# Two groups of node tiles instead of three in the prologue of an attention stage

### What is the reference?

```python
def _layernorm(x, axis=-1, eps=1e-05):
    m = jnp.mean(x, axis=axis, keepdims=True)
    v = jnp.var(x, axis=axis, keepdims=True)
    return (x - m) / jnp.sqrt(v + eps)

# end of the GAT: skip path, its own layer norm with gain and bias
out = out.reshape(n, HEADS * C) + gat_bias
out = out + x @ skip_W + skip_b
mu = out.mean(-1, keepdims=True)
var = ((out - mu) ** 2).mean(-1, keepdims=True)
gat = (out - mu) * jax.lax.rsqrt(var + EPS_LN) * ln_g + ln_b
x = _layernorm(x + gat, axis=-1)
# the attention
Q = x @ Wq; K = x @ Wk; V = x @ Wv
e = jnp.sum(Q[receiver] * K[sender], axis=-1) * d ** (-0.5)
m = jax.ops.segment_max(e, receiver, num_segments=num_nodes)
w = jnp.exp(e - m[receiver])
denom = jax.ops.segment_sum(w, receiver, num_segments=num_nodes)
numer = jax.ops.segment_sum(w[:, None] * V[sender], receiver, num_segments=num_nodes)
x = _layernorm(x + (numer / denom[:, None]) @ Wo, axis=-1)
```

### What was edited?

Both layer norms, the turns and the query projections go in two groups, of 12 and 13 tiles. The eight chunks of queries go as three and five; the fifth of the second group uses PSUM bank 4 again and waits until ScalarE has copied chunk 3 out of it. TensorE makes the first half of the scores of tile 0 right after the second turn is copied, then all five projections, then the second half. The end of the stage keeps its three groups, under the name ENDS.

```diff
-        GROUPS = ((0, 12), (12, 20), (20, 25))
-        CHUNKS = ((0, 1, 2), (3, 4, 5), (6, 7))
-        CHUNK_BANK = (0, 1, 2, 3, 4, 7, 4, 7)
+        GROUPS = ((0, 12), (12, 25))
+        ENDS = ((0, 12), (12, 20), (20, 25))
+        CHUNKS = ((0, 1, 2), (3, 4, 5, 6, 7))
+        CHUNK_BANK = (0, 1, 2, 4, 5, 6, 7, 4)
...
             def queries(n):
                 pe.wait_ge(xt_out, n + 1)
                 for b in CHUNKS[n]:
+                    if b == 7:
+                        pe.wait_ge(query_out, 4)
                     pe.matmul(ps[:, CHUNK_BANK[b], 0:CW], joint[:, 0], k.XT[:, b * CW:(b + 1) * CW], start=True, stop=True
...
             turn_x(0)
             queries(0)
             turn_x(1)
+            pe.wait_ge(query_out, 3)
+            pe.wait_ge(xt_out, NG)
+            score(0, 0, 0)
             queries(1)
-            turn_x(2)
-            pe.wait_ge(query_out, 4)
-            score(0, 0, 0)
-            pe.wait_ge(query_out, 6)
-            queries(2)
-            pe.wait_ge(xt_out, NG)
             score(0, 0, 1)
...
             take_turned(0, x_turned, xt_out)
             take_queries(0)
-            deviate(1, 2)
             take_turned(1, x_turned, xt_out)
             take_queries(1)
-            take_turned(2, x_turned, xt_out)
-            take_queries(2)
...
             add_skip(1)
             centre(0, 0)
             measure_norm(1)
-            add_skip(2)
             centre(0, 1)
-            measure_norm(2)
-            centre(0, 2)
             gain(0)
             measure_norm(0)
             gain(1)
             centre(1, 0)
             measure_norm(1)
-            gain(2)
             centre(1, 1)
             finish_norm(1)
-            measure_norm(2)
-            centre(1, 2)
-            finish_norm(2)
             lowest(0, 0, 0)
             lowest(0, 0, 1)
```

More of the change, by code:

```diff
@@ L1568, in _ @@
             pe.wait_ge(taken, NT * NPIECE + NPIECE)
-            for n in range(NG):
+            for n in range(len(ENDS)):
                 if n < 2:
@@ L1573, in _ @@
                     pe.wait_ge(last_by_act, n)
-                for t in range(*GROUPS[n]):
+                for t in range(*ENDS[n]):
                     b, c = tile_columns(t)
@@ L1610, in take_turned @@
             def take_turned(n, turned_by, out, before=0):
-                first, end = GROUPS[n]
+                first, end = (ENDS if before else GROUPS)[n]
                 act.wait_ge(turned_by, before + n + 1)
@@ L1673, in _ @@
             act.wait_ge(mean_ready, 2 * NG + 1)
-            for first, end in ((SHARE, GROUPS[1][1]), GROUPS[2]):
+            for first, end in ((SHARE, ENDS[1][1]), ENDS[2]):
                 for t in range(first, end):
@@ L1849, in last_tiles @@
                 last.then_inc(last_by_dve, 1)
-            last_tiles(*GROUPS[0])
+            last_tiles(*ENDS[0])
             dve.wait_ge(deg_turned, 1)
             dve.tensor_copy(inv_t[:], ps[0:NT, 7, 0:P]).then_inc(deg_copied, 1)
-            last_tiles(GROUPS[1][0], SHARE)
+            last_tiles(ENDS[1][0], SHARE)
             steps.step(dve.tensor_reduce(most_all[:], ps[0:1, 7, P:2 * P], AX_X, ALU.max))
```

### Where does the old version spend its time?

How to read it: one execution, slowest core, us unless ns; L and a number is a source line. 1 busy time by engine, 2 the same in 40 slices (tenths; PEclk the granted TensorE clock), 3 DMA queues, 4 the chain that set the end, 5 groups by cost and what they waited for, 6 DMA issues and landing times. The chain is left out here.

```text
span 2236.2 us, 43469 instructions
## 1 busy us (share of the span) xinstructions
PE 1847.5 (83%) x16094; PEld 1417.7 (63%) x16095; DVE 1760.9 (79%) x1845; ACT 1192.3 (53%) x2206; POOL 120.1 (5%) x225
## 2 busy tenths in 40 slices
PE   3466666699788888888889888885799999899997
PEld 2466666344467666666667666765588888755655
DVE  4999999100479999999999999995688888677376
ACT  1466666100476777667676777766566666500201
POOL 4000000000000000000000000000000000011010
PEclk9899999799999999999999999996899999999999
DMA  4599999999330444224441344215355555299194
GB/s 112 144 251 250 251 250 251 235 272 272 82 98 25 118 119 119 49 71 119 120 105 30 105 119 119 76 46 119 71 124 123 123 118 147 89 369 403 62 405 151
DMA packets 482577, 341.91 MB, mean 153 GB/s; under 512 B 322696, under 2 KB 474528, under 8 KB 475856
## 3 DMA queue, kind: packets, MB, share of 16 engines
q1 hardware_dynamic: 476864, 337.05, 54.4%
q10 hardware_dynamic: 4928, 2.20, 0.4%
q0 software_dynamic: 720, 1.77, 0.3%
HBM read 214.05 MB, written 126.94 MB: 152 GB/s over the span
## 5 line engine op out<-in xcount | busy, mean ns | idle before, releaser
L1029 ACT ACTIVATE exponentials<-gr_ps,att_cols 128x256 f32<-128x256 f32 (+1 forms) x1300 | 487.3, 487 | 183.3 <-PE gr_ps L884 181.4
L884 PE MATMUL gr_ps<-ident,gr_r 128*128 128x128 f32 (+1 forms) x2500 | 379.3, 292 | 68.9 <-DVE gr_r L1236 67.0
L884 PEld LDWEIGHTS gr_ps<-ident,gr_r 128*128 128x128 f32 (+1 forms) x2500 | 284.6, 148 | 150.5 <-issue 126.8
L917 PE MATMUL gr_ps<-exponentials,heads 128*33 128x128 f32 (+1 forms) x5000 | 357.0, 276 | 14.0 <-DVE exponentials L1242 14.0
L1242 DVE SCALAR_TENSOR_TENSOR exponentials<-exponentials,gr_count_t 128x3072 f32<-128x3072 f32 (+1 forms) x104 | 341.1, 3280 | 25.3 <-ACT exponentials L1029 24.5
L1203 DVE CUSTOM_DVE_ANT_0 gr_unread<-gr_src_rows,gr_closed 128x3125 bf16<-128x3125 f32 (+1 forms) x100 | 344.2, 3442 | 12.9 <-ACT gr_src_rows L1083 12.5
L518 PE MATMUL bm_ps<-bm_hot 128*100 128x100 bf16 (+1 forms) x3168 | 222.7, 226 | 120.0 <-DVE bm_hot L476 120.0
L917 PEld LDWEIGHTS gr_ps<-exponentials,heads 128*33 128x33 f32 x5000 | 249.7, 112 | 78.2 <-issue 51.3
L518 PEld LDWEIGHTS bm_ps<-bm_hot 128*100 128x100 bf16 x3168 | 206.1, 125 | 136.6 <-DVE bm_hot L476 136.6
L552 ACT ACTIVATE bm_stage<-bm_ps 96x800 f32<-96x800 f32 x264 | 205.9, 829 | 137.8 <-PE bm_ps L518 136.9
L476 DVE TENSOR_TENSOR bm_hot<-bm_hot,near 128x2400 bf16<-128x2400 bf16 x132 | 185.8, 1408 | 18.9
(11 more groups left out here) (316 smaller groups left out, 2006.4 us busy)
## 6 DMA issues: line engine op xcount, KB each, us to landing
adjacency<-bm_stage SPq DMA_DIRECT2D x264, 300.0 KB, 3.3
count_pair<-adjacency SPq DMA_DIRECT2D x37, 1600.0 KB, 8.6
count_more<-count_by_source SPq DMA_DIRECT2D x30, 1600.0 KB, 8.3
count_by_source<-gr_count_t SPq DMA_DIRECT2D x12, 3200.0 KB, 17.2
gr_src_rows<-adjacency SPq DMA_DIRECT2D x20, 1600.0 KB, 15.0
count_pair<-count_by_source SPq DMA_DIRECT2D x20, 1600.0 KB, 8.3
count_more<-adjacency SPq DMA_DIRECT2D x13, 1600.0 KB, 8.4
gr_count_t<-adjacency SPq DMA_DIRECT2D x5, 1600.0 KB, 14.9
```

Of the source, the lines that this page charges most:

```text
L884: last = pe.transpose(ps[:, i % RINGS, c:c + n], r[0:n, slot(g, h) + j, s * P:(s + 1) * P], k.ident[0:n, 0:n])
L917: last = pe.matmul(ps[j * PAIR:j * PAIR + C + 1, 7, 0:rows(g)], heads[:, h, s, :], e[:, s, c:c + rows(g)], start=s == 0, stop=s == NT - 1, ...
L1029: last = act.activation(e[:, s, places(g, h)], ps[:, i % RINGS, c:c + w], ACT.Exp, bias=cols[:, h, s:s + 1])
```

### What were the times without the change?

| what | value |
|---|---|
| median of 3 runs | 2240.2 us (2238.01 to 2242.32) |
| time of the profiled execution | 2237.89 us |
| its span | 2236.2 us |
| mean granted clock of TensorE | 0.958 |
| busy: PE, DVE, ACT, POOL | 83%, 79%, 53%, 5% |
| part of the chain of waits named (L1985, last stage) | PE 9% |

### What did the forecast say?

A chain of DVE and ACT handing the norms to each other bounds the time, not one engine's rate. Gain 2.9 us earlier, 1.4 us given back, nearly nothing behind: -1.5 us, to 2238.7 us (2236.0 to 2241.8).

### Did it help?

About level: a run takes 0.16% less time than it did.

With the change the kernel takes 2235.69 us (median of 20 runs, 2231.94 to 2240.62) where the kernel before takes 2240.12 us (20 runs, 2235.37 to 2244.66). The ratio, which goes by the means (2236.33 and 2240.00 us) and not by the medians, is 0.9984, with a 95% interval of 0.9976 to 0.9991: about 3.6 us less, 2.0 to 5.4 us. The execution that was profiled took 2239.35 us with a span of 2237.6 us, so its span is not shorter than the 2236.2 us of the profiled execution before. A difference of 3 us can't be read from two spans; it has to be read inside the stretch that changed.

The account below looks back on a forecast made before the run.

Parts of the forecast that it names:

- First step: In the norms of the prologue: the second norm's gain of group 0 starts near 1557.1 instead of 1560.04, about 2.9 us earlier.
- The delay that it had for ACT's first scaling: First norm: added tiles in the second skip sum delay ACT's twelve-tile scaling by about 0.7 us, to 1551.6.
- Second step: Second norm: the second group's gain, two passes over 13 tiles instead of 8, costs 1.4 us more ahead of the centring.
- Third step: From TensorE's first turn to the second score half of tile 0: nearly nothing changes, the start stays 1.5 us earlier.
- the price of the projections: Five projections between the score halves of tile 0: 3.8 us, priced by four matmuls in 1.51 us.
- The strongest way to a slower kernel: TensorE's clock stays at 1.2 GHz until the second score half: some 8.5 us more, 2247.2 us; over 0.2% slower: 0.06.
- Everything behind the second score half moves with it: After the second score half of tile 0 starts: all later work shifts with that start, forecast 1.5 us earlier.

### Why was the prediction right, and which terms were mis-sized?

The forecast was 2238.7 us, 1.5 us faster than before, with 84% on a change within 0.2%. The kernel became 0.16% faster (ratio 0.9984, 0.9976 to 0.9991), some 3.6 us. The direction and the mechanism held; the size was too small, as 1.5 us lies below the 2.0 to 5.4 us of that interval. The median of 2235.69 us lies 0.3 us below the range of 2236.0 to 2241.8 us, and the ratio on the 2240.2 us that the forecast started from, 2236.6 us, is inside it.

**The main cause** is one exchange less between ACT and DVE in the first layer norm. In the three-group kernel DVE started the gain of the second norm only when the third group's root had come from ACT, behind ACT's scaling of eight tiles. From the second group's root to the third's, with the hand-over and that scaling in between, ACT took 3.91 us (1555.51 to 1559.42); with two groups this is gone, at the price of 0.66 us by which the first scaling starts later. With the first norm alone in two groups, TensorE's first turn came 3.19 us earlier after the first skip sum (27.40 us instead of 30.59), and that kernel was 0.9984 (0.9975 to 0.9993) of the time before, the same as the whole change. With the second norm alone in two groups the first turn came 1.32 us later, since the gain and bias pass over 13 tiles instead of 8 ahead of the centring that ScalarE waits for. With both, 28.75 us: 1.84 us earlier.

The gain of the first twelve tiles itself needs only ACT's scaling of these tiles, which ended at 1555.60 us in the kernel before. It started at 1560.04 because it stands behind the third group's centring in DVE's program. An earlier place in that program might bring as much without larger groups; no run tried it.

**First step, the start of the second norm's gain: right, a little small.** The forecast had 2.9 us earlier; the traces show 3.18 us (12.63 us after the first skip sum instead of 15.81). The delay that it had for ACT's first scaling, 0.7 us by the larger second skip sum, measured 0.66 us (7.31 us after the first skip sum instead of 6.65).

**Second step, the larger second group gives 1.4 us back: right.** In the centring of the second norm's first group, 23.68 us after the first skip sum instead of 25.52, only 1.84 us were left, so it gave back 1.34 us. So TensorE's first turn was 1.84 us earlier instead of 1.5.

**Third step, behind the first turn nothing changes: wrong by 0.62 us.** The forecast let the larger second group and the five projections between the two score halves take back all that the missing third turn frees. Most of the error is the price of the projections. Each leaves two matmul records, and the forecast had 0.38 us for each of the ten, which is the 1.51 us of a group of four divided by four. But those 1.51 us contain the end of the group's last matmul, which overlaps the next group. From start to start the ten took 3.36 us (1588.41 to 1591.77), not 3.8. The second turn with its copy took 3.27 us instead of 3.4, and the first score half 2.76 us instead of 2.85. That TensorE no longer waits for DVE's read of the first half (0.93 us before) came as forecast. With both norms in two groups and TensorE's turns, projections and order left alone, the stretch from TensorE's first turn to DVE's read of the second score half, less the first three projections, whose clock varies, stayed at 17.24 us (17.23 before). With TensorE's part of the change it was 16.61 us in both traces.

**The strongest way to a slower kernel didn't happen.** It had the low clock of 1.2 GHz last until the second score half. The granted clock was 0.50 (1.2 GHz) while the first projections began and 1.00 (2.4 GHz) from 1583 to 1592 us, before as after, and TensorE's pause of 1.69 us ahead of the first half didn't bring it down.

**Everything behind the second score half moves with it: right for the loop over the tiles, and for the rest only as far as the times can tell.** The loop over the tiles took 348.34 us in all four traces of the kernel before and of the change. With 21.1 us of added sums on DVE ahead of the gain, the kernel took 1.0077 (1.0062 to 1.0091) of the time before, 20.8 us more than with the change alone, give or take some 4 us.

**What stays open.** The traces account for 1.84 + 0.62 = 2.46 us, a ratio of 0.9989, inside both intervals measured for the change. The middle of the measurements is 3.4 to 3.6 us. The kernel with both norms in two groups and TensorE's part as before measured 0.9981 (0.9972 to 0.9990) where its trace shows 1.85 us, 0.9992. So about 1 us, or 2.4 us in that kernel, has no place in a trace. Noise alone may be the reason for the first; for the second the interval only just rules it out. The last stage is no explanation: in both traces of the change it was 2.1 to 2.5 us longer than in the two of the kernel before, and whether the change causes that is open too. The start of the prologue, which hangs on code that wasn't changed, varied by 3.55 us between two traces of one kernel, and this can't be averaged from so few.

### What carries over to other kernels?

Where two engines hand small groups to each other, count the exchanges on the path and see what stands in each engine's queue ahead of the short step that the other waits for: here a root of 0.3 us stood behind eight scalings, and one group less removed that. A larger group then costs where a whole-group pass stands ahead of such a step, so that two norms in a row need not have the same grouping: the first in two and the second in three groups reached the first turn 1.35 us sooner than both in two, though the ratios of these two kernels to the one before (0.9984 each) don't tell them apart. Price a run of pipelined matmuls from start to start, and read an effect of 0.1% in stretches of the timeline between two events of the changed part, with the stretch whose clock varies kept apart.

### What did the hardware show?

The loop of 25 tiles repeats to 0.04 us in 348.3 us in seven of eight traces, while stages that begin with a pause of TensorE don't: there the clock rose at different moments of the same work. The same six projection matmuls took 2.28 us at a granted clock of 1.00, and 4.36 us where it was 0.51 on average.

Late in the loop TensorE pauses for about 2 us. In seven of eight traces the granted clock then fell, and the next 26 matmuls took 4.56 to 4.70 us; in one it stayed up and they took 3.07 us, which is the 1.6 us by which that trace's loop is shorter (346.71 us). First the kernel before, then the one with the first norm alone in two groups (of each the timeline, then a window: stretch, us, PE busy, granted clock, DMA share, GB/s):

```profile
1930.44 0.38 PE L1504 MATMUL ar_ps<-ident,ar_p 128*128 128x128 f32 x1 [2.04 <-ACT ar_pt L1598]
1930.61 4.66 PE L1514 MATMUL ar_ps<-ar_values,ar_pt 128*128 128x128 f32 x26
```

```profile
1930.00:1934.00 4.00, 3.56 (x18) 0.57 0.34 83
```

```profile
1924.59 0.30 PE L1509 MATMUL ar_ps<-ident,ar_p 128*128 128x128 f32 x1 [2.04 <-ACT ar_pt L1603]
1924.72 3.07 PE L1519 MATMUL ar_ps<-ar_values,ar_pt 128*128 128x128 f32 x26
```

```profile
1924.00:1928.00 4.00, 3.42 (x31) 1.00 0.25 61
```

The Trainium skill, in "TensorE: Matmul & The Clock Gate", section "What's actually happening", says that the point at which the clock changes varies between runs: "it depends on where in the window your first matmul lands". The traces agree that it varies, with 3.86 and 4.36 us for the same three projections in two traces of one kernel; what it depends on, they don't show.
